# Layer 0's projections moved into the front of a graph kernel, with smaller scatter groups

## The diff under test

1. The q, k and v projections of layer 0 are made in the front, tile by tile (125 nodes), one tile behind the sums. TensorE's order is given below. The stage of its own is gone; layer 1 keeps it.
2. Keys and values of layer 0 are stored to HBM (`k_heads`, `v_heads`) and loaded head by head when the attention begins. In SBUF the values are laid out by head.
3. VectorE makes the one-hots ahead of the first tallies; 2 blocks of tallies come before `needed` and 3 behind it.
4. The counts are merged in 5 pieces of 500 columns, one tile ahead. Of the bias, VectorE takes `max(cnt, 1)`, ScalarE the logarithm and `relu(1 - cnt)`, VectorE the last sum.
5. A group has 2 columns of edges where it had 4, so a tally spans 250 edges where it spanned 500; a group of one copy waits for the group before on the same copy.
6. `x` is loaded again for each tile into a ring of 4, and x1 is stored tile by tile. The last norm has a ring of 6 rows for 8.

```diff
-GC = 4
+GC = 2
-PER_ROW = 2
+PER_ROW = 4
-EARLY = 5
+EARLY = 2
+AHEAD = 5
...
+    k_heads = dram("k_heads", [H * 128, N], F16)
+    v_heads = dram("v_heads", [H * P, NT * 2 * DH], F16)
...
@@ front, vector @@
-                for k in range(EARLY):
-                    tallies(k)
                 for q in range(QP):
                     ...                                   # one-hots
+                for k in range(EARLY):
+                    tallies(k)
                 for half in range(HALVES):
                     ...                                   # needed
+                for k in range(EARLY, AHEAD):
+                    tallies(k)
...
+                merge(0)
+                for t in range(NT + 2):
+                    if t >= 2:
+                        low_v(t - 2)
+                    if t < NT:
+                        least(t)
+                    if 1 <= t <= NT:
+                        low_q(t - 1)
+                    if t < NT:
+                        mask(t)
+                    if t + 1 < NT:
+                        merge(t + 1)
+                    if 1 <= t <= NT:
+                        low_k(t - 1)
+                    if t < NT:
+                        convolve(t)
...
+                def least(t):
+                    ...
+                    for k in range(NKC):
+                        dve.tensor_scalar(bias[b][:, piece(k)], cnt[b][:, piece(k)], 1.0, None, ALU.max).then_inc(least_ready, 1)
+                def mask(t):
+                    ...
+                        dve.scalar_tensor_tensor(bias[b][:, piece(k)], cnt[b][:, piece(k)], MASKED, bias[b][:, piece(k)],
+                                                 ALU.mult, ALU.add).then_inc(bias_ready, 1)
-                    steps.done(dve.tensor_scalar(bias[b][:, :], cnt[b][:, :], 1.0, 1.0, ALU.min, ALU.subtract))
...
@@ front, scalar @@
+                def absent(t):
+                    act.wait_ge(cnt_turned, NKC * (t + 1))
+                    act.wait_ge(least_ready, NKC * (t + 1))
+                    act.activation(cnt[t % 2][:, :], cnt[t % 2][:, :], ACT.Relu, bias=1.0, scale=-1.0).then_inc(log_ready, 1)
...
@@ front, tensor @@
+                def project(t, name, ps, summed, read, count):
+                    ...
+                    for o in range(FC):
+                        for k in range(FC):
+                            mm = pe.matmul(ps[:, o * P:(o + 1) * P], lhsT=weights[name][:, k, o * 128:(o + 1) * 128],
+                                           rhs=xt[:, k, nodes], start=(k == 0), stop=(k == FC - 1))
+                for t in range(NT + 1):
+                    if t < NT:
+                        turn(t, 0)
+                        turn(t, 1)
+                        add(t, 0)
+                        turn(t, 2)
+                        add(t, 1)
+                    if t >= 1:
+                        turn_x1(t - 1)
+                    if t < NT:
+                        turn(t, 3)
+                        add(t, 2)
+                    if t >= 1:
+                        pe.wait_ge(xt_ready, t)
+                        project(t - 1, "wq_sb", q_ps, q_summed, q_scaled, FC)
+                    if t < NT:
+                        turn(t, 4)
+                        add(t, 3)
+                    if t >= 1:
+                        project(t - 1, "wk_sb", k_ps, k_summed, k_low, 1)
+                    if t < NT:
+                        add(t, 4)
+                    if t >= 1:
+                        project_v(t - 1)
...
@@ transformer @@
-            projections(nc, named, psum_of, sb_of, g, layer)
-            weights.close()
+            if layer > 0:
+                projections(nc, named, psum_of, sb_of, g, layer)
+                weights.close()
...
@@ attention, sync @@
+                def load_head(h):
+                    sp.dma_start(keys[:, h, :], g["k_heads"][h * 128:(h + 1) * 128, :]).then_inc(heads_loaded[h // 2], 16)
+                    load_rows(sp, values[:, h, :, :].rearrange("p t e -> p (t e)"), g["v_heads"][h * P:(h + 1) * P, :], heads_loaded[h // 2])
...
-                for t in range(2):
-                    load_queries(t)
-                    for c in range(NKC):
-                        load_mask(t, c)
+                load_queries(0)
+                for c in range(NKC):
+                    if layer == 0 and c < 2:
+                        load_head(c)
+                    load_mask(0, c)
+                if layer == 0:
+                    for h in range(2, H):
+                        load_head(h)
+                load_queries(1)
+                for c in range(NKC):
+                    load_mask(1, c)
...
@@ final_norm @@
-    GROUP, BANKS, ROWS = 4, 8, 8
+    GROUP, BANKS, ROWS = 4, 8, 6
```

More of the change, by code:

```diff
@@ L166, in gnn_kernel @@
         xt = sb(top, "xt", [128, FC, N])
+        vec = sb(top, "vec", [128, 30])
         front(nc, sem, psum, sb, locals())
@@ L205, in front @@
         with ExitStack() as first:
+            x_sb = sb(first, "x_sb", [P, NT, D])
             w0_sb = sb(first, "w0_sb", [128, FC, D])
@@ L242, in front @@
             cnt = [sb(second, f"cnt{b}", [P, N]) for b in range(2)]
-            logc = sb(second, "logc", [P, N])
             bias = [sb(second, f"edge_bias{b}", [P, N]) for b in range(2)]
-        deg_ps = psum(ctx, "deg_ps", [HI, LO])
-        needed_ps = psum(ctx, "needed_ps", [NT, 2 * 128])
+            xr = [sb(second, f"x_ring{r}", [P, D]) for r in range(XR)]
+            weights = dict(wq=g["wq"], wk=g["wk"], wv=g["wv"])
+            projection_weights(sb, second, weights)
+            bq8 = sb(second, "bq8", [128, FC])
+            qf = sb(second, "qf", [128, FC, P])
+            q_both = [sb(second, f"q_both{b}", [128, FC, 2, P], F16) for b in range(2)]
+            k_hi = [sb(second, f"k_hi{b}", [128, FC, P], F16) for b in range(2)]
+            k_lo = [sb(second, f"k_lo{b}", [128, FC, P], F16) for b in range(2)]
+            v_both = [sb(second, f"v_both{b}", [P, H, 2 * DH], F16) for b in range(2)]
+        with ExitStack() as first:
+            deg_ps = psum(first, "deg_ps", [HI, LO])
+            needed_ps = psum(first, "needed_ps", [NT, 2 * 128])
+        q_ps = psum(ctx, "q_ps", [128, BANK])
+        k_ps = psum(ctx, "k_ps", [128, BANK])
+        v_ps = psum(ctx, "v_ps", [P, BANK])
         turn_ps = [psum(ctx, f"turn_ps{b}", [128, BANK]) for b in range(2)]
@@ L292, in front @@
         cnt_t_used = sem("cnt_t_used")
+        x_back = [sem(f"x_back{r}") for r in range(XR)]
         x1_ready = sem("x1_ready")
-        x1_stored = sem("x1_stored")
+        x1_stored = [sem(f"x1_stored{r}") for r in range(XR)]
+        vec_loaded = sem("vec0_loaded")
+        weights_loaded = sem("weights0_loaded")
+        bq_ready = sem("bq0_ready")
+        q_summed, k_summed, v_summed = sem("q0_summed"), sem("k0_summed"), sem("v0_summed")
+        q_scaled = sem("q0_scaled")
+        q_high, k_high, v_high = sem("q0_high"), sem("k0_high"), sem("v0_high")
+        q_low, k_low, v_low = sem("q0_low"), sem("k0_low"), sem("v0_low")
+        qkv_stored = [sem("qkv0_stored0"), sem("qkv0_stored1")]
+        QKV = 6 * 16 + BOTH
         x1_var = sem("x1_var")
@@ L324, in stores @@
                     store_rows(sp, bias_rows[t * P:(t + 1) * P, :], bias[t % 2][:, :], bias_stored[t % 2])
[L325 to L337, removed]
@@ L338, in _, with store_x1, store_q @@
-                stores(NT - 1)
+                def store_x1(t):
+                    sp.wait_ge(x1_ready, t + 1)
+                    store_rows(sp, x1_rows[:, t * D:(t + 1) * D], xr[t % XR][:, :], x1_stored[t % XR])
+                def store_q(t):
+                    b = t % 2
+                    sp.wait_ge(q_low, t + 1)
+                    for odd in range(2):
+                        sp.dma_start(q_tiles[t * DH:(t + 1) * DH, :].rearrange("d (c o x) -> d o c x", o=2, c=FC)[:, odd, :, :],
+                                     q_both[b][64 * odd:64 * odd + 64, :, :, :].rearrange("p c s n -> p c (s n)")
+                                     ).then_inc(qkv_stored[b], 16)
@@ new lines, in store_k, with store_v @@
+                def store_k(t):
+                    b = t % 2
+                    sp.wait_ge(k_low, t + 1)
+                    for part, tile in ((0, k_hi[b]), (1, k_lo[b])):
+                        for odd in range(2):
+                            rows_of = k_heads[:, t * P:(t + 1) * P].rearrange("(c o s d) n -> o s d c n", c=FC, o=2, s=2)
+                            sp.dma_start(rows_of[odd, part, :, :, :], tile[64 * odd:64 * odd + 64, :, :]).then_inc(qkv_stored[b], 16)
+                def store_v(t):
+                    sp.wait_ge(v_low, t + 1)
+                    store_rows(sp, v_heads[:, t * 2 * DH:(t + 1) * 2 * DH].rearrange("(h p) e -> p h e", h=H), v_both[t % 2][:, :, :],
+                               qkv_stored[t % 2])
@@ new lines, in _ @@
+                load_weights(sp, weights, 0, weights_loaded)
+                for t in range(XR - 1):
+                    load_x(t)
```

(135 more changed lines are left out.)

79 lines of the change are left out of this document (36 added, 43 removed).

## The program it belongs to

```python
deg  = maximum(segment_sum(ones, dst), 1)                 # N = 2500, E = 40000
h    = maximum(layernorm(x), 0)
hw   = deg**-0.5 * (h @ weight)                           # the front
x    = x + maximum(segment_sum(hw[src], dst) * deg**-0.5 + bias, 0)
h    = maximum(layernorm(x), 0)
for l in range(2):
    q = ((h @ Wq[l].T + bq[l]) * 64**-0.5).reshape(n, 8, 64)   # the projections
    k = (h @ Wk[l].T).reshape(n, 8, 64)
    v = (h @ Wv[l].T).reshape(n, 8, 64)
    scores = einsum('ehd,ehd->eh', q[dst], k[src])        # softmax over the edges into a node
    ...                                                   # weighted sum of v[src], Wo, batch norm, feed-forward, batch norm
out = x + layernorm(h, ln_g, ln_b)
```

## The kernel as it stood

| what | value |
|---|---|
| time, median of 3 | 3626.06 us (3625.68 to 3629.82) |
| the profiled execution's own time | 3621.36 us |
| its span | 3619.5 us |
| busy share of PE, DVE, ACT, POOL | 84%, 65%, 52%, 62% |
| mean granted TensorE clock | 0.945 of full speed |
| first and last start of a scatter add | 76.6 and 915.3 us |
| PE busy, 720 to 810 us (20 tiles' sums) | 45.77 of 90 us, clock 0.73 |
| PE busy, 1100 to 1140 us (projections) | 40.00 of 40 us, clock 1.00 |
| PE busy, 1260 to 1300 us (attention) | 39.61 of 40 us, clock 1.00, DMA share 0.90 |

### Its profile

One profiled execution on the slowest core, in us unless ns is written; L12 is line 12 of the kernel. 1 busy time (PEld: TensorE's weight loads), 2 busy tenths in 40 slices (PEclk: granted clock), 3 DMA queues, 4 the chain that ended last, 5 costly groups with the idle time before them and its releaser, 6 DMA issues. The chain is left out here.

```text
span 3619.5 us, 70328 instructions
## 1 busy us (share of the span) xinstructions
PE 3049.1 (84%) x24162; PEld 2377.0 (66%) x24162; DVE 2364.8 (65%) x6711; ACT 1898.4 (52%) x3816; POOL 2244.9 (62%) x1979
## 2 busy tenths in 40 slices
PE   1460997556699899999999998998999999999986
PEld 1220453223377688888888887676888888888875
DVE  6898553232111788888888885224788888888856
ACT  0120443222122677777777771124787777777734
POOL 2888888888100677777777770003777777777734
PEclk9995998777799999999999999999999999999997
DMA  9444563443322999999999981226999999999961
GB/s 369 63 82 96 117 144 57 77 81 62 99 46 57 172 165 165 163 167 168 163 163 165 167 148 52 46 46 134 166 167 167 161 160 168 167 161 168 156 134 57
DMA packets 1255283, 476.66 MB, mean 132 GB/s; under 512 B 1203970, under 2 KB 1229595, under 8 KB 1246114
## 3 DMA queue, kind: packets, MB, share of 16 engines
q1 hardware_dynamic: 1114028, 440.24, 62.2%
q0 software_dynamic: 133120, 0.80, 3.7%
q10 hardware_dynamic: 7788, 31.21, 2.5%
HBM read 138.70 MB, written 70.75 MB: 58 GB/s over the span
## 5 line engine op out<-in xcount | busy, mean ns | idle before, releaser
L1189 DVE CUSTOM_DVE_ANT_0 prob<-s_ps,mask 125x500 f32<-125x500 f32 x1600 | 1058.6, 673 | 278.5 <-PE s_ps L1036 215.7
L971 POOL TENSOR_TENSOR staged<-prob,staged 125x500 f16<-125x500 f32 x960 | 1066.4, 1117 | 165.4 <-ACT staged L965 104.6
L1126 ACT ACTIVATE prob<-prob,neg_max 125x1000 f32<-125x1000 f32 (+1 forms) x960 | 954.8, 995 | 118.8 <-DVE scrap L1195 117.9
L1036 PE MATMUL s_ps<-keys,queries 128*125 128x500 f16 x3200 | 945.0, 377 | 30.4 <-DVE chunk_max L1189 15.7
L371 POOL DMA_INDIRECT counts<-count,cell x320 | 743.4, 2323 | 167.1 <-issue 95.7
L1067 PEld LDWEIGHTS o_ps<-values,across 125*125 125x125 f16 x7680 | 590.1, 138 | 205.0 <-issue 56.1
L1067 PE MATMUL o_ps<-values,across 125*125 125x128 f16 x7680 | 606.2, 222 | 40.8 <-DMA across<-staged 40.1
L965 POOL CAST staged<-prob 125x500 f16<-125x500 f32 x640 | 386.4, 604 | 377.5 <-ACT prob L1126 229.9
L1202 DVE TENSOR_TENSOR p_lo<-t_ps,p_hi 125x500 f16<-125x500 f32 x640 | 431.9, 675 | 90.9 <-ACT p_hi L1136 90.4
L1047 PE MATMUL t_ps<-identity,prob 125*125 125x125 f32 x2560 | 412.8, 284 | 9.2 <-ACT agg L1146 9.0
L1136 ACT CAST p_hi<-t_ps 125x500 f16<-125x500 f32 x640 | 361.8, 565 | 91.7 <-PE t_ps L1047 91.0
(11 more groups left out here) (139 smaller groups left out, 3709.7 us busy)
## 6 DMA issues: line engine op xcount, KB each, us to landing
mask<-bias_rows SPq DMA_DIRECT2D x200, 218.8 KB
counts<-xt ACTq DMA_DIRECT2D x8, 3054.0 KB, 38.2
parts<-counts SPq DMA_DIRECT2D x20, 1093.8 KB
bias_rows<-edge_bias SPq DMA_DIRECT2D x20, 1093.8 KB
queries<-q_tiles SPq DMA_DIRECT2D x80, 250.0 KB, 4.4
pair_row<-pair_flat SPq DMA_DIRECT2D x40, 437.5 KB
across<-staged SPq DMA_TRANSPOSE x960, 3.3
q_tiles<-q_both SPq DMA_DIRECT2D x80, 125.0 KB, 3.0
```

The source lines that it names most:

```text
L971: engine.tensor_tensor(here[0:P, BPC:2 * BPC, 0:P], prob[u % PROBS][:, k * KC:(k + 1) * KC].rearrange("p (s c) -> p s c", s=BPC), here[0:P ...
L1036: mm = pe.matmul(s_ps[n % SB][:, 0:KC], lhsT=queries[b][:, h, part, :], rhs=keys[:, h, c * KC:(c + 1) * KC], start=(part == 0), stop=(part ...
L1126: act.activation(here, here, ACT.Exp, bias=neg_max[u % 4][:, :], accum_out=sums[u // H % 2][:, u % H, piece:piece + 1]).then_inc(exped, 1)
L1189: dve.tensor_tensor_reduce(out=prob[u % PROBS][:, at], in0=s_ps[n % SB][:, 0:KC], in1=bias[b][:, at], scale=1.0, scalar=MASKED, op0=ALU.ad ...
```

## On the chip

Run time went down by 4.0%.

The changed kernel takes 3485.88 us (median of 4, 3481.09 to 3488.91) against 3627.94 us beside it: a ratio of 0.9601, 95% interval 0.9575 to 0.9626. It is 142 us faster; 198 us were forecast, and 3486 us lies just above the range (3395 to 3480). The profiled execution took 3488.91 us, its span is 3487.1 us.

The account below looks back on a forecast made before the run. The front waits for GpSimd's scatter, then a projection stage overlaps nothing. Terms: 3626 - 224 (stage) + 20 (last tile) - 30 (scatter) + 35 (attention's start) = about 3427 us; predicted 3430 us, range 3395 to 3480 us.

Parts of the forecast that it names:

- the projection stage: Between front and attention: a stage that overlaps nothing leaves the path as its work moves into the front, 224 us off.
- a faster scatter: GpSimd's adds in the front: less VectorE work beside them lets the scatter end an estimated 30 us earlier.
- the last tile's projections: End of the front: only these products and stores remain behind the last sums, about 20 us added.
- a later start of the attention: Attention's start: 10 MB more of keys and values to load, about 30 us, and smaller terms of 5 us.
- A tile with its projections: TensorE in the front: near 31 us a tile, which fits as the scatter delivers one only each 39 to 42 us.
- waits of an add for the one three issues back: Scatter, groups of two: 1.5 us stalls in every pair cost 240 us, 3640 us or more; held for unlikely, no own chance.

## Afterwards

### Why the prediction was right about the gain and wrong about its size

The forecast was 3430 us, with a range of 3395 to 3480 us, against 3628 us before; 3486 us were measured. Its sum took 224 us off for the projection stage and 30 us for a faster scatter, and added 20 us for the last tile's projections and 35 us for a later start of the attention.

**Main cause of the gain.** The stage that only projected is gone. It took 223.8 us, from the last store of the front at 954.34 us to the attention's first load at 1178.12 us; the forecast took it at 224. TensorE was idle in part while it waited for the scatter (from 720 to 810 us 45.77 us busy of 90 at a clock of 0.73), and the projections went into those gaps. The forecast read this idle time from the row of the sums, which has only 2.8 us of it; it stands before the turns of the counts, which wait for VectorE to merge them, as VectorE waits for their load (kernel before):

```profile
L635 PE MATMUL turn_ps<-identity,cnt 125*125 125x125 f32 x400 | 67.6, 308 | 246.2 <-DVE cnt L502 246.2
```

```profile
DVE cnt L502 <- DMA parts<-counts: 281.6, 13, 29.7
```

A tile with its projections took 30.9 us of TensorE in the stretch where it catches up (the bias stores start at 335.07 and, six tiles on, at 520.62 us); 31 were forecast, and the first tile came at 273.9 us where 275 were forecast.

**The step that failed** is the scatter's term. The forecast said that the scatter would end 30 us earlier, and named waits of an add for the one three issues back only as a way to the other side: 1.5 us in every pair of columns was held for unlikely, some waits for likely, and the sum had no term for them. Instead the last add started 30.5 us later, a miss of 61 us, which is nearly all of the 67 us between the forecast and the measured difference of the spans. The adds did get shorter, by 90.3 us in all (2323 to 2041 ns, 320 of them), more than was forecast. But the waits for adds to land grew from 1.2 to 115.3 us: not a little in each of 160 groups, but 34 waits of 3.4 us in the mean and up to 14.2 us. Of the 115.3 us, 94.9 fall behind 250 us, where the tiles' transfers run; between 560 and 880 us eight waits of 6.7 to 7.8 us end 14 to 16 us after a tile's burst of transfers began. Two more, of 9.0 and 9.6 us, come before 106 us, ahead of any tile. The forecast set the median time to landing, 4.3 us, against 6.9 us, and named the 14 us of a busy stretch without putting a price on it. In the kernel before (all adds, then those from 450 to 530 us):

```profile
DMA to landing us min/median/max: 3.5/4.3/18.5
```

```profile
DMA to landing us min/median/max: 3.6/5.2/14.0
```

They cost next to nothing (1.2 us) while four-column groups gave 11.5 us of room.

The runs show this from three sides. Groups of four in the changed kernel: 10.9 us of such waits, last add at 871.1 us, 3462.9 us. Groups of two in the kernel before, with none of the new transfers: 70.5 us of waits and 3679.8 us against 3625.4 us. Groups of four with the short tallies kept, each edge counted in a scattered cell of its own (which leaves the graph out of the result): 4.6 us of such waits, last add at 851.9 us, 3393.3 us. In the last one the scatter ended 63 us earlier than in the kernel before; with 63 in place of 30 the forecast's sum gives 3394 us. So its other terms were right together, though two of them were off by about 9 us in opposite directions there (29 us for 20 at the end of the front, 26 us for 35 from the attention's first load on).

The Trainium skill, in "DMA: Bandwidth & Descriptors", section "Anatomy of one DMA — SWDGE (gpsimd) path", says that the fixed cost of such a DMA is mostly its completion, as the semaphore is updated only once the write is confirmed, which can cause "a surprisingly long delay", above all when the target is HBM. The traces agree on the kind: in the kernel before GpSimd was done with an add after 1.99 us in the median, but it landed only after 4.3 us, and in the changed kernel the wait of 7.7 us at 648 us ended 14.7 us after the add's start. How much of that is the confirmation of the write, no run here separates.

**Why groups of four alone gained only 23 us.** In the changed kernel they move the last add 75 us forward but make each of 320 tallies longer (about 0.26 us, 84 us in all). The first tile then starts at 347.6 us, TensorE is 99% busy through the sums, and the attention begins 646 us behind that start. With groups of four, short tallies and scattered cells it was 647 us from a start at 272.8 us. So in the changed kernel two chains lie close together, the scatter and TensorE, and a smaller group, with its shorter tallies, starts TensorE's sooner and makes the scatter's later.

**Terms of the right kind and a wrong size.** Between the last load of counts and the end of the front 29.2 us were added, where 20 were forecast: besides the last tile's own projections, those of the tile before are still mixed into the last sums. The attention and all behind it take 31.6 us longer for 35 forecast; TensorE waits 25.1 us for the first values to come back from HBM, where it had waited 7.3 us for its first queries. With the loads of heads 4 to 7 moved behind the first masks 13.5 us of it came back.

**Why the adds got shorter.** In the kernel before, the adds from 79 to 105 us took 3.7 to 4.2 us, beside the one-hots and the passes for `needed`; in the changed kernel these are over before the first add. Later an add beside a VectorE TENSOR_SCALAR over 2500 columns took 3 us and more. Putting one such pass back cost 11.5 us of the adds' 90.3 us. Two more parts can be read from the traces. The seven slow adds from 79 to 105 us took 28.6 us, 15 us more than seven of 1.99 us. And with groups of four in the changed kernel the adds took 680.2 us with tallies over 500 edges and 660.0 us with short tallies and scattered cells, so the shorter tallies are worth about 20 us. The other 44 us, an estimate by difference, stay with the passes that were cut into pieces and the rest, which wasn't tested. The Trainium skill, in "SBUF — State Buffer", section "SBUF: two separate sides", says that GpSimd can't write the descriptors of its DMAs while a VectorE operation in a two-port mode holds the port pair they share. With the pass put back, an add that began 0.95 us before the end of a 1.57 us TENSOR_SCALAR took 2.81 us, 0.82 us more than 1.99 us, which agrees with it.

### What to carry to other kernels

Where an engine waits for its own transfers, read the slowest landings in the busiest stretch, not the median: here room of 11.5 us between an issue and the wait for it covered nearly all of the bursts that another queue put in between, and 6.9 us did not. A change that shortens the room and adds bursts pays for both. Work moved into idle gaps of one engine costs its room elsewhere, so write down both chains (here scatter and TensorE) with their starts and their paces, and ask of each parameter which of them it moves. A large block of loads at the head of a queue can delay what is behind it (here 13.5 us came back when half of it was moved back); issue first only what the first steps need.

### What the runs showed of the hardware that was not expected

In the kernel before with groups of two columns, the first add of the scatter lay beside a row of one-hot comparisons (TENSOR_TENSOR on bf16) and took 22.2 us instead of 2. It ended at 98.6 us, 6 us behind the last comparison and beside the passes for `needed`. In the kernel before itself, the adds beside the same kinds of operation took 3.7 to 4.2 us each. So what held this one add so long stays open. The timelines of GpSimd and of VectorE (the comparisons go on without a gap to 92.6 us):

```profile
76.38 22.23 POOL L371 DMA_INDIRECT counts<-count,cell  x1 [69.64 <-DMA counts<-xt]
```

```profile
76.36 2.82 DVE L429 TENSOR_TENSOR onehot_lo<-digit,ramp 125x2560 bf16<-125x2560 bf16 x1
...
89.77 2.82 DVE L429 TENSOR_TENSOR onehot_lo<-digit,ramp 125x2560 bf16<-125x2560 bf16 x1
92.51 4.10 DVE L436 SCALAR_TENSOR_TENSOR below<-dst_i,group_i 125x320 bf16<-125x320 int32 x10
```

And where the adds go matters for other queues too: with neighbouring edges' cells 10 bytes apart the DMA share from 180 to 270 us was 0.83, with the same adds spread about 1.6 KB apart 0.59, and VectorE waited 46.1 us for its rows of pairs in the former, 6.0 us in the latter. The whole kernel took 3438.9 us in the former and 3393.3 us in the latter.
